# Third pass of a two-layer normalised residual kernel: 128 tiles without a loop, and the stores issued two and two

### Which function is being tuned?

```python
x = x + clifford_linear(gn(x), w0) + b0          # layer 0, along the last axes
v = gn(x)                                        # layer 1
h = sign(batchnorm(v, g1, be1))
h = grouped_conv3x3(h, sign(conv_w) * scale)     # 16 groups
h = batchnorm(h, g2, be2) + v
x = x + where(h > 0, h, prelu_a * h)
```

### What does the change do?

The third pass is written out: `laps` goes, and all engines run 128 tiles in straight line, with constants for the slots and the values waited for. The stores are issued in another order: in each tile from the third on, ahead of that tile's loads, SyncE issues two of the four stores of the pair before, e = 0 in the even tile and e = 1 in the odd one.

```diff
-            def store_out(i, c):
-                pair = c // 2
-                for e in range(2):
-                    for d in range(2):
-                        unit = 4 * (3 * i + c // 4) + 2 * d + e
-                        sp.dma_start(row(ob, unit)[:, :, 512 * (pair % 2):512 * (pair % 2) + 512],
-                                     out_slot(pair % 3)[:, e, d]).then_inc(out_stored[pair % 3], 16)
-
-            def pass3(i, c):
-                t = LAPS * i + c
-                if until_lap(i, c, T3 - 3):
+            def store_out(pair, e):
+                for d in range(2):
+                    sp.dma_start(ob[4 * (pair // 2) + 2 * d + e][:, :, 512 * (pair % 2):512 * (pair % 2) + 512],
+                                 out_slot(pair % 3)[:, e, d]).then_inc(out_stored[pair % 3], 16)
+
+            def pass3(t):
+                if t >= 2:
+                    sp.wait_ge(added, 4 * (t // 2 * 2))
+                    store_out(t // 2 - 1, t % 2)
+                if t + 3 < T3:
                     sp.wait_ge(affine_done, 4 * t + 4)
-                    load_h3(i, c + 3)
+                    load_h3(t + 3)
                     sp.wait_ge(x1_rebuilt, PARTS * (t + 1))
-                    load_y3(i, c + 3)
-                if c % 2 == 0 and from_lap(i, c, 2):
-                    sp.wait_ge(added, 4 * t)
-                    store_out(i, c - 1)
-
-            laps(sp, pass3, T3)
+                    load_y3(t + 3)
+
+            for t in range(T3):
+                pass3(t)
...
-            laps(act, pass3, T3)
+            for t in range(T3):
+                pass3(t)
...
-            laps(dve, pass3, T3)
+            for t in range(T3):
+                pass3(t)
...
-            laps(pe, pass3, T3)
+            for t in range(T3):
+                pass3(t)
```

More of the change, by code:

```diff
@@ L41 @@
 HELPED = 3
-LAPS = 12
 PARTS = 4 * NQ - HELPED
@@ L303, in until @@
             return not (isinstance(i, int) and SLOTS * i + c >= n)
[L305 to L322, removed]
         def row(ap, b):
@@ L412, in _, with load_y3, load_h3 @@
             rounds(sp, pass2, T2, 2 * HEAD)
[L414 to L419, removed]
+            def load_y3(t):
+                sp.dma_start(y3_slot(t % 3).rearrange("p c d e n f -> p (c d e n f)"),
+                             y_four[t // 4, t % 4]).then_inc(y3_loaded[t % 3], 16)
+            def load_h3(t):
+                sp.dma_start(h3_slot(t % 3), h_four[t // 4, t % 4]).then_inc(h3_loaded[t % 3], 16)
             for s in range(SLOTS):
@@ L425, in _ @@
                 store_h(loops2, c)
-                load_y3(0, c - 1)
+                load_y3(c - 1)
                 if c < 3:
-                    load_h3(0, c - 1)
-            load_h3(0, 2)
+                    load_h3(c - 1)
+            load_h3(2)
             for s in range(SLOTS):
                 sp.wait_ge(h_stored[s], 16 * (T2 // SLOTS))
-            def store_out(i, c):
-                pair = c // 2
-                for e in range(2):
-                    for d in range(2):
-                        unit = 4 * (3 * i + c // 4) + 2 * d + e
-                        sp.dma_start(row(ob, unit)[:, :, 512 * (pair % 2):512 * (pair % 2) + 512],
-                                     out_slot(pair % 3)[:, e, d]).then_inc(out_stored[pair % 3], 16)
-            def pass3(i, c):
-                t = LAPS * i + c
-                if until_lap(i, c, T3 - 3):
+            def store_out(pair, e):
[7 more added lines that the diff above has]
+                if t + 3 < T3:
                     sp.wait_ge(affine_done, 4 * t + 4)
-                    load_h3(i, c + 3)
+                    load_h3(t + 3)
                     sp.wait_ge(x1_rebuilt, PARTS * (t + 1))
-                    load_y3(i, c + 3)
-                if c % 2 == 0 and from_lap(i, c, 2):
-                    sp.wait_ge(added, 4 * t)
-                    store_out(i, c - 1)
-            laps(sp, pass3, T3)
+                    load_y3(t + 3)
+            for t in range(T3):
+                pass3(t)
             sp.wait_ge(added, 4 * T3)
-            store_out((T3 - 8) // LAPS - 1, LAPS + 7)
+            for e in range(2):
+                store_out(T3 // 2 - 1, e)
             for s in range(3):
@@ L677, in _, with relu @@
             unpack(last, SLOTS - 1)
-            def relu(i, c, m):
-                t, ch = LAPS * i + c, 4 * (c % 4) + m
+            def relu(t, m):
+                ch = 4 * (t % 4) + m
                 act.wait_ge(affine_done, 4 * t + m + 1)
-                if m > 1 or from_lap(i, c, 1):
+                if t > 0 or m > 1:
                     act.wait_ge(combined, 4 * t + m - 1)
@@ L685, in relu, with rebuild_x1, pass3 @@
                                scale=-1.0).then_inc(relu_done, 1)
-            def rebuild_x1(i, c, part):
-                u, n, half, g = part // NQ, part % NQ, c % 2, c // 4 % 3
-                act.activation(out_slot(c // 2 % 3)[:, u % 2, u // 2, n, 4 * S * half:4 * S * (half + 1)].rearrange(
+            def rebuild_x1(t, part):
+                u, n, half, g = part // NQ, part % NQ, t % 2, t // 4 % 3
+                act.activation(out_slot(t // 2 % 3)[:, u % 2, u // 2, n, 4 * S * half:4 * S * (half + 1)].rearrange(
                                    "p (c f) -> p c f", f=S),
-                               y3_slot(c % 3)[:, :, u // 2, u % 2, n], ACT.Identity, bias=gnb[:, g, u, 0, n:n + 1],
+                               y3_slot(t % 3)[:, :, u // 2, u % 2, n], ACT.Identity, bias=gnb[:, g, u, 0, n:n + 1],
                                scale=gnb[:, g, u, 1, n:n + 1]).then_inc(x1_rebuilt, 1)
             act.wait_ge(bn2_scaled, 3)
[L697 to L703, removed]
+            def pass3(t):
+                pair = t // 2
+                act.wait_ge(gn_copied, t // 4 + 1)
+                act.wait_ge(y3_loaded[t % 3], 16 * (t // 3 + 1))
+                if t % 2 == 0 and pair >= 3:
+                    act.wait_ge(out_stored[pair % 3], 64 * (pair // 3))
                 for m in range(4):
                     for part in range(max(4 * m, HELPED), 4 * m + 4):
-                        rebuild_x1(i, c, part)
-                    relu(i, c, m)
-            laps(act, pass3, T3)
+                        rebuild_x1(t, part)
+                    relu(t, m)
+            for t in range(T3):
+                pass3(t)
         @block.vector
@@ L984, in _, with copy_gn, affine @@
                 dve.wait_ge(h_stored[s], 16 * (T2 // SLOTS))
[L986 to L990, removed]
+            def copy_gn(b):
+                if b >= 3:
                     dve.wait_ge(x1_rebuilt, PARTS * (4 * b - 8))
-                dve.tensor_scalar(gnb[:, c // 4 % 3, :, :, :], stats, 1.0, None, ALU.mult).then_inc(gn_copied, 1)
-            def affine(i, c, m):
-                ch = 4 * (c % 4) + m
+                dve.tensor_scalar(gnb[:, b % 3, :, :, :], gn[:, 4 * b:4 * b + 4, :, :], 1.0, None, ALU.mult).then_inc(
+                    gn_copied, 1)
+            def affine(t, m):
+                ch = 4 * (t % 4) + m
                 if m == 0:
[L998 to L1002, removed]
+                    dve.wait_ge(y3_loaded[t % 3], 16 * (t // 3 + 1))
+                    dve.wait_ge(h3_loaded[t % 3], 16 * (t // 3 + 1))
+                if t > 0:
+                    dve.wait_ge(added, 4 * t + m - 3)
+                parts = h3_slot(t % 3).bitcast(U16).rearrange("p (c d f e) -> p c e d f", c=4, d=2, e=2)
                 for e in range(2):
@@ L1006, in affine, with help_x1, finish @@
                                                     in0=parts[:, m, e], scalar=scale,
-                                                    in1=y3_slot(c % 3)[:, m, :, e].rearrange("p d n f -> p d (n f)"),
+                                                    in1=y3_slot(t % 3)[:, m, :, e].rearrange("p d n f -> p d (n f)"),
                                                     op0=ALU.mult, op1=ALU.add)
                 last.then_inc(affine_done, 1)
-            def help_x1(i, c, part):
-                half, g, pair, u, n = c % 2, c // 4 % 3, c // 2, part // NQ, part % NQ
+            def help_x1(t, part):
+                half, g, pair, u, n = t % 2, t // 4 % 3, t // 2, part // NQ, part % NQ
                 if part == 0:
-                    dve.wait_ge(gn_copied, 3 * i + c // 4 + 1)
-                    if c % 2 == 0 and from_lap(i, c, 6):
-                        dve.wait_ge(out_stored[pair % 3], 64 * (2 * i + pair // 3))
+                    dve.wait_ge(gn_copied, t // 4 + 1)
+                    if t % 2 == 0 and pair >= 3:
+                        dve.wait_ge(out_stored[pair % 3], 64 * (pair // 3))
                 dve.tensor_scalar(out_slot(pair % 3)[:, u % 2, u // 2, n, 4 * S * half:4 * S * (half + 1)].rearrange(
                                       "p (c f) -> p c f", f=S),
-                                  y3_slot(c % 3)[:, :, u // 2, u % 2, n], gnb[:, g, u, 1, n:n + 1],
+                                  y3_slot(t % 3)[:, :, u // 2, u % 2, n], gnb[:, g, u, 1, n:n + 1],
```

(32 more changed lines are left out.)

### What did one profiled run look like?

One profiled execution on the slowest core, in us unless ns is written; L12 is line 12 of the kernel. 1 busy time (PEld: TensorE's weight loads), 2 busy tenths in 40 slices (PEclk: granted clock), 3 DMA queues, 4 the chain that ended last, 5 costly groups with the idle time before them and its releaser, 6 DMA issues.

```text
span 4376.5 us, 74413 instructions
## 1 busy us (share of the span) xinstructions
PE 3626.6 (83%) x19916; PEld 2379.7 (54%) x20172; DVE 3989.2 (91%) x8598; ACT 3755.8 (86%) x5393; POOL 1475.0 (34%) x3476
## 2 busy tenths in 40 slices
PE   6999999999999998999999997666666666666665
PEld 5999999999999995444444443222222222222221
DVE  5999999999999998999999998998888888888887
ACT  7999999999999996877777776888787787777786
POOL 3888898888888885000000000000000000000000
PEclk9999999999999999999999998999999999999998
DMA  5999999999999998999999998999999999999999
GB/s 185 330 329 330 328 329 330 328 331 328 331 326 329 331 329 316 416 416 417 416 416 417 416 416 331 412 417 408 399 404 397 393 396 392 391 402 390 394 398 376
DMA packets 647215, 1612.88 MB, mean 369 GB/s; under 512 B 23666, under 2 KB 286578, under 8 KB 614322
## 3 DMA queue, kind: packets, MB, share of 16 engines
q1 hardware_dynamic: 647090, 1611.72, 98.6%
HBM read 940.55 MB, written 671.09 MB: 368 GB/s over the span
## 4 chain that ended last, share of the span: by engine, by line
issue 36%; ACT 30%; SPq 19%; DMA 6%; PE 4%; DVE 4%; ACTq 0%; POOL 0%; DVEq 0%; POOLq 0%
SPq L439 16%; ACT low L598 13%; ACT low L604 9%; DMA ring_y<-y_scratch 4%; PE psT L1065 3%; SPq L419 2%; ACT low L690 2%; ACT ring_x L690 2%; DMA low<-y_scratch 1%; DVE psT L1005 1%; ACT low L591 1%; ACT late L684 1%; SPq L415 1%; DVE low L1031 1%; DVE psV L1005 1%
## 5 line engine op out<-in xcount | busy, mean ns | idle before, releaser
L1082 PEld LDWEIGHTS psV<-W0T,low 128*128 128x128 f32 x8192 | 1076.7, 192 | 36.9
L1082 PE MATMUL psV<-W0T,low 128*128 128x128 f32 x8192 | 1080.5, 275 | 18.6 <-ACT low L591 5.2
L1173 PE MATMUL psT<-late,early 128*128 128x512 f32 x1024 | 566.2, 685 | 370.1 <-ACT late L684 369.9
L795 DVE BATCH_NORM_STATS2 early<-low 128x6 f32<-128x128 f32 x4096 | 867.9, 274 | 0.0
L785 DVE SCALAR_TENSOR_TENSOR low<-psV,x_r,ring_x 128x1024 f32<-128x1024 f32 x512 | 657.2, 1284 | 64.8 <-PE psV L1082 56.2
L1173 PE MATMUL psV<-late,early 128*128 128x512 f32 x1024 | 507.2, 618 | 227.7 <-ACT late L684 227.6
L882 DVE BATCH_NORM_STATS2 h_tup<-ring_x 128x6 f32<-128x512 uint16 x1024 | 630.9, 679 | 0.5
L497 POOL TENSOR_SCALAR ring_y<-low,u_r,u_nm 128x1024 f32<-128x1024 f32 x508 | 603.0, 1203 | 35.6 <-POOL gn L516 35.6
L1173 PEld LDWEIGHTS psT<-late,early 128*128 128x128 f32 x1024 | 196.5, 211 | 739.0 <-ACT late L684 589.0
L604 ACT ACTIVATE low<-ring_x,x_ms 128x1024 f32<-128x1024 f32 x512 | 585.6, 1144 | 0.0
L1065 PE MATMUL psT<-ident,ring_x 128*128 128x128 f32 x4096 | 539.5, 275 | 15.0 <-ACT rank_lhs L610 0.4
(11 more groups left out here) (165 smaller groups left out, 4771.5 us busy)
## 6 DMA issues: line engine op xcount, KB each, us to landing
ring_x<-in_x SPq DMA_DIRECT2D x128, 2048.0 KB, 8.8
y_scratch<-ring_y SPq DMA_DIRECT2D x128, 2048.0 KB, 11.3
ring_x<-y_scratch SPq DMA_DIRECT2D x256, 1024.0 KB, 10.5
ring_y<-y_scratch SPq DMA_DIRECT2D x86, 2048.0 KB, 15.4
out<-ring_x SPq DMA_DIRECT2D x172, 1024.0 KB, 20.4
h_scratch<-ring_x SPq DMA_DIRECT2D x256, 512.0 KB, 11.2
low<-h_scratch SPq DMA_DIRECT2D x86, 1024.0 KB, 12.9
low<-y_scratch SPq DMA_DIRECT2D x42, 2048.0 KB, 16.6
```

The lines of the kernel that those rows point to most:

```text
L795: last = dve.bn_stats(z_tup[:, s, j, 2 * r:2 * r + 2, :].rearrange("p h t -> p (h t)"), ring_z[:, c % 2, SL * j + 2 * S * r:SL * j + 2 * S ...
L1082: last = pe.matmul(psV[:, j % 2, P * r:P * (r + 1)], ring_gT[:, j, P * r:P * (r + 1)], W0T[:, :], start=False, stop=(r % 4 == 3))
L1173: last = pe.matmul(h_acc[m][:, BANK * e:BANK * (e + 1)], diag[:, 4 * (c % 4) + m, :], relu_slot(m)[:, BANK * e:BANK * (e + 1)], start=Fals ...
```

### How fast was the old version?

| | |
|---|---|
| median of 3 runs | 4374.11 us (4367.49 to 4377.44) |
| the profiled execution's own time | 4378.27 us |
| span of its trace | 4376.5 us |
| TensorE / VectorE / ScalarE busy | 83% / 91% / 86% of the span |
| GpSimd busy | 34% |
| DMA | 1612.88 MB, mean 369 GB/s |
| instruction fetches (queue of kind instruction) | 125 packets, 1.16 MB |

### What was predicted before the run?

The prediction took DMA transfers to bound the third pass; 14 us for the loop's jumps and about 25 us for the stores' order gave 4374 - 39 = 4335 us, range 4295 to 4375.

### Faster or slower?

The edit saved 1.6% of the run time.

The changed kernel took 4303.71 us (median of 4 runs, 4301.92 to 4306.82) against 4373.7 us before (4 runs): a ratio of 0.9843, 95% interval 0.9831 to 0.9854, or 70 us less. The profiled execution took 4306.82 us, its trace spans 4305.0 us. Busy shares: TensorE 83%, VectorE 93%, ScalarE 87%; instruction fetches fell from 125 packets to 87.

The account below looks back on a forecast made before the run.

Parts of the forecast that it names:

- the loop's jumps: Third pass: nine loop iterations, each jump costing about 1.5 us because the queue works through most of it; 14 us saved.
- The limit: Third pass: transfers bound it at 393 GB/s, about 13.3 us a tile; 414 GB/s held over 1,370 us would save 70 us.
- The stores' term: Third pass, SyncE's queue: four 1 MB stores at once delay the next loads; issuing two and two saves about 25 us.
- The rival: Third pass: stores ahead make loads 1 us later every second tile, 64 us less 14; about 4424 us; slower: chance 0.12.

### Why was the prediction right, and where a term was too small?

The forecast was 4335 us, with a range of 4295 to 4375 us; the kernel took 4303.7 us. The direction and the range were right; the gain was 70 us where 39 us were forecast (14 us for the loop's jumps, 25 us for the order of the stores), because the first of the two terms was too small.

**The limit was read rightly.** The forecast said that transfers bound the pass at 393 GB/s, below the 414 GB/s that it held at its start, and that the higher rate all through would save 70 us; it then counted on little more than half. The change runs at 409 to 421 GB/s and saved 70 us. That the two figures meet is in part luck: 393 GB/s was the lowest stretch before, where the mean from 3000 to 4200 us was 397 GB/s, and the mean after is 417 GB/s, above the 414 that were counted on. The ground for counting on half, that the DMA engines' share stood near 1 already, did not hold: the share went from 1.02 to 1.03 while the rate rose from 397 to 417 GB/s. With the pass's output stores left out the engines needed 11.9 us a tile against 12.45 us in the change (5.24 MB at 421 GB/s), so the transfers do set its pace, by a small margin.

**The main cause is the computing engines' jumps back, and their price was the term that failed.** The forecast gave a jump 1.5 us, 14 us in all, on the ground that the queue of transfers works through most of one. It counted nine; a loop of nine turns jumps back eight times. Writing the pass out with the old order of the stores took it to 4329.6 us, 39 us less; with the new order it was worth 50 us (4353.7 us with the loop, 4303.7 without). In that order, a kernel in which TensorE, VectorE and ScalarE still looped took 4352.3 us and one in which only SyncE did 4309.8 us: 42.5 us, or 5.3 us for each of eight jumps back. The ground was sound for a mere stall: nine stalls of 4.2 us on VectorE without a jump cost 8 us at most, 0.9 us each. The engines alone need 11.9 us a tile where the transfers take 12.45 us, so they catch up 0.55 us in each, 6.6 us in twelve tiles.

What the forecast missed is that a jump back leaves the transfers slower in the tiles that follow. In a kernel with 24 tiles to a turn, whose first jump back comes at 3287 us, the rate was 420 GB/s from 3000 to 3250 us and 405 GB/s from 3400 to 3650 us, and load packets took 0.3 us too long in 250 us before the jump and 9.6 us after it. The rate stayed there to the end of a turn, 405 GB/s from 3750 to 3900 us. So the 5.3 us are an average and not the price of one jump: with three jumps back in place of eight, the kernel still took 4334.2 us, 30.5 us more than the change by the medians and 26 us by the ratios, 9 to 10 us a jump, although VectorE stood for 4.5 us at each. Whether a single jump back would do the same no run tells. One turn of 60 tiles, with registers in those tiles and no jump back, took 4309.7 us.

TensorE's clock does not order the kernels. It was mostly granted its upper level of 2.4 GHz, with short stretches at 1.2 GHz: from 3000 to 4200 us 0.95 of full speed on average before and 0.98 after. But with four stores in a row and no loop it was 0.94 at 410 GB/s, lower than before at a higher rate, and with the nine stalls 0.97 from 3400 to 3600 us at the change's 420 GB/s.

The Trainium skill ("Runtime: NRT & Kernel Launch", section "Instruction fetch mechanics") states that a taken branch to code outside the loaded window stops the engine until a transfer has brought it. The rows agree on the stop (VectorE 5.0 to 5.4 us on average, ScalarE up to 7.1 us) and on the fetches (125 packets with the loop, 87 without). The slower tiles behind the jump are what this case's traces show.

**The stores' term was sized about right.** The forecast gave 25 us to issuing them two and two. It was 15 to 17 us with the loop kept, and 24 to 26 us without it (4329.6 us with four in a row against 4303.7 us; 0.9898 against 0.9843 of the kernel before). But its reading was half wrong. It took SyncE's 18.5 us at a store's issue for the cost. SyncE stands at some issue nearly all the time after the change too, and written out with four in a row it stood 19.7 us although 39 of the 70 us had been gained. What goes with four in a row is slow load packets: written out, 29.8 us too long in 1,200 us, against 10.4 us with two and two. In the kernel before they stood at the end of a block of loads.

**The rival did not come true.** Stores ahead of the loads were to make the loads late, for 4424 us. With the same pairs of stores behind the loads instead the kernel took 4317.4 us, 14 us more, and not less; there ScalarE waited 147 us for output buffers, a wait that the change does not have. With the four stores in a row the place made no difference (4327.0 and 4329.6 us).

**The load excess orders the kernels.** The load excess is what the 16 KB and 8 KB load packets took beyond their medians of 611 and 309 ns from 3000 to 4200 us, in us and shared out over the 16 DMA engines. Beside it, the time as a ratio to the kernel before:

| third pass | load excess | ratio |
|---|---|---|
| loop, four in a row (before) | 57.0 | 1 |
| only the computing engines loop, two and two | 43.1 | 0.9950 |
| loop, two and two | 43.0 | 0.9961 |
| 24 tiles to a turn, two and two | 32.7 | 0.9902 |
| written out, four in a row behind | 29.8 | 0.9898 |
| written out, four in a row ahead | 20.9 | 0.9895 |
| written out, two and two behind | 19.5 | 0.9874 |
| the change and nine stalls of VectorE | 14.4 | 0.9851 |
| one turn of 60 tiles, two and two | 14.4 | 0.9852 |
| only SyncE loops, two and two | 12.5 | 0.9856 |
| the change | 10.4 | 0.9843 |
| written out, one store ahead of each load | 5.2 | 0.9832 |
| written out, stores issued by GpSimd | 6.9 | 0.9886 |
| the change without the output stores | 49.4 | 0.9680 |

The last two stand outside the order: with GpSimd's stores the excess was small, but ScalarE waited for output buffers, and without the stores the DMA engines' share was 0.65, so that slow packets held up little. Most neighbours in the table lie within each other's intervals. From before to the change 46.6 us of excess went in 1,200 us; over the pass (1,685 us in the trace before, where the forecast took 1,640, and 1,614 us after) this would be about 64 us of the 70, an estimate.

**What stays open** is why load packets stay slow after a jump. One thing was tried as a sign: how far the last of the 16 DMA engines to report a transfer was behind the fifteenth, as the median from 3600 to 4200 us. It was 2.6 us in the kernel before, in that with the loop and two and two, and in that in which only the computing engines loop, but 0.2 us in the change. It does not part the kernels, though: with one store ahead of each load, as fast as the change, it was 2.2 us, and with 24 tiles to a turn 1.1 us. So such a lag alone does not make a kernel slow. The change too had slow load packets late in the pass without any jump (3.3 us of its excess from 3900 to 4000 us), so a jump is not their only cause.

### What carries over to other kernels?

Where transfers set the pace, judge a loop by the rate of the transfers in the tiles before and after its first jump back, not by the idle time at the jump: the stall may be hidden and the lower rate behind it not. A long issue need not be what costs: here it was as long in a kernel that was 39 us faster. So look for the rate's dips and for what stands in the queue there before blaming the instruction that waits. When a stretch of the same pass already runs faster, the change that makes the rest like it can bring the whole difference.

### What did the runs show of the hardware that I had not expected?

- Behind a jump back of the computing engines the transfers that SyncE has queued run slower: 420 GB/s before the first jump back and 405 GB/s in the tiles after it, with 24 tiles to a turn. SyncE's own jumps do not do it: from 3400 to 3600 us 420 GB/s with SyncE looping and 402 GB/s with the computing engines looping, 42.5 us between the two kernels.
- A stop of 4.2 us on VectorE, with up to 4.6 us on ScalarE, is nearly free at 420 GB/s (0.9 us each).
- The reports of the 16 DMA engines on one transfer move apart in the course of the pass. In the change the last came 3.2 us after the first at its start (2800 to 2960 us) and 6.4 us from 3600 us on; with the output stores left out, at a share of 0.65, it was 0.5 us all along. From about 3600 us on slow load packets showed in the change as well, and in the other written-out kernels whose stores SyncE issues two and two. A wide spread alone is not enough for them: with one store ahead of each load it was 7.5 us, at the lowest load excess.
